# Experts of the third layer as one row of 36 items, and weight products of two later stages moved one stage ahead

**Profile.** How to read it: one execution, slowest core, us unless ns; L and a number is a source line. 1 busy time by engine, 2 the same in 40 slices (tenths; PEclk the granted TensorE clock), 3 DMA queues, 4 the chain that set the end, 5 groups by cost and what they waited for, 6 DMA issues and landing times. The chain is left out here.

```text
span 1960.5 us, 34561 instructions
## 1 busy us (share of the span) xinstructions
PE 1591.2 (81%) x12217; PEld 1053.6 (54%) x12274; DVE 1228.3 (63%) x4228; ACT 825.5 (42%) x1760; POOL 628.1 (32%) x766
## 2 busy tenths in 40 slices
PE   3368667898779897656999799979867878999888
PEld 1147433464447787644343376745545645677555
DVE  6868546674379899444666233337848875898531
ACT  2232245376236786742455443315643400333322
POOL 4604121540024535304641000024212125777121
PEclk8677777899879999877999799879988978999989
DMA  2000000420036767604320000023110000000000
GB/s 87 0 12 1 10 30 16 115 69 12 7 129 218 290 227 276 227 23 121 92 68 19 18 1 0 1 63 81 47 63 1 1 1 1 3 2 2 2 1 22
DMA packets 81332, 115.59 MB, mean 59 GB/s; under 512 B 8464, under 2 KB 62608, under 8 KB 80400
## 3 DMA queue, kind: packets, MB, share of 16 engines
q0 software_dynamic: 18432, 67.38, 9.7%
q1 hardware_dynamic: 60144, 44.90, 8.4%
q10 hardware_dynamic: 2592, 1.18, 0.3%
HBM read 88.85 MB, written 1.05 MB: 46 GB/s over the span
## 5 line engine op out<-in xcount | busy, mean ns | idle before, releaser
L2671 POOL DMA_INDIRECT f_rows<-tree_table,f_index x128 | 128.8, 1006 | 183.5 <-PE f_ps_y L2872 80.9
L82 POOL TENSOR_TENSOR rstd<-moments,shared_sb 128x12 f32<-128x12 f32 (+3 forms) x22 | 4.6, 207 | 476.1 <-DVE moments L66 476.0
L2872 PE MATMUL f_ps_y<-f_rows,shared_sb 128*128 128x128 f32 x1024 | 127.3, 286 | 32.6 <-ACT f_rows L2944 32.6
L2944 ACT ACTIVATE f_rows<-f_rows,f_low_act 128x128 f32<-128x128 f32 x512 | 153.0, 387 | 0.8
L2872 PEld LDWEIGHTS f_ps_y<-f_rows,shared_sb 128*128 128x128 f32 x1024 | 122.5, 200 | 38.6 <-ACT f_rows L2944 35.4
L1695 ACT ACTIVATE x_probs<-x_ps_z 128x768 f32<-128x768 f32 (+1 forms) x128 | 117.5, 918 | 57.2 <-PE x_ps_z L1554 42.0
L2771 DVE CUSTOM_DVE_ANT_0 f_rows<-f_rows,f_xn 128x128 f32<-128x128 f32 x512 | 111.1, 287 | 22.7 <-DMA f_rows<-tree_table,f_index 22.7
L1380 DVE TENSOR_REDUCE x_minus_max<-x_ps_s 128x4 f32<-128x1024 f32 x64 | 78.1, 1225 | 63.2 <-PE x_ps_s L1554 63.1
L2188 ACT ACTIVATE f_hT<-f_ps_h,weights 128x512 f32<-128x512 f32 x72 | 48.6, 685 | 72.0 <-PE f_ps_h L2123 70.2
L2123 PE MATMUL f_ps_h<-f_xnT,weights 128*128 128x512 f32 x144 | 76.3, 658 | 3.0 <-ACT f_hT L2188 3.0
L2135 PEld LDWEIGHTS f_ps_y<-weights,f_hT 128*128 128x128 f32 x576 | 70.3, 193 | 14.3 <-issue 12.6
(11 more groups left out here) (673 smaller groups left out, 4147.8 us busy)
## 6 DMA issues: line engine op xcount, KB each, us to landing
x_queries<-x_pieces SPq DMA_DIRECT2D x96, 64.0 KB, 2.1
x_keys<-x_pieces SPq DMA_DIRECT2D x84, 64.0 KB, 2.1
a_queries<-a_pieces SPq DMA_DIRECT2D x48, 64.0 KB, 2.1
weights<-w_L_ffn SPq DMA_DIRECT2D x1, 2953.5 KB, 11.0
a_keys<-a_pieces SPq DMA_DIRECT2D x42, 64.0 KB, 2.1
weights<-w_L_ffn SPq DMA_DIRECT2D x1, 2449.0 KB, 9.8
weights<-w_L_ffn SPq DMA_DIRECT2D x1, 2176.0 KB, 9.8
f_rows<-tree_table,f_index POOLq DMA_INDIRECT x128, 6.0
```

Source lines behind the costliest of these rows:

```text
L2671: pool.indirect_dma_start(rows[:, place(u, j), tree, :], None, g.tree_table, bass.IndirectOffsetOnAxis(index[:, u % 2, low, j * TREES + tr ...
L2872: last = pe.matmul(ps_y[:, u % SUMS, j, :], g.ident, rows[:, place(u, j), tree, OUT + f * D:OUT + (f + 1) * D], start=False, stop=(low, j, ...
L2944: last = a.activation(row, row, ACT.Copy, scale=low_act[:, u % 3, j * TREES + tree, f:f + 1])
```

**Timings so far.**

| what | value |
|---|---|
| median of three runs (range) | 1955.61 us (1953.25 to 1962.5) |
| profiled execution: its time, its span | 1962.35 us, 1960.5 us |
| TensorE, weight loads, VectorE, ScalarE, GpSimd busy | 1591.2, 1053.6, 1228.3, 825.5, 628.1 us |
| granted TensorE clock, mean | 0.885 |
| expert stage, 1120.60 to 1165.00 us: TensorE busy, clock | 43.95 of 44.40 us, 0.88 |
| expert stage, 1165.00 to 1206.00 us: TensorE busy, clock | 39.84 of 41.00 us, 0.96 |
| expert stage, 1206.00 to 1247.00 us: TensorE busy, clock | 40.22 of 41.00 us, 0.92 |
| expert stage, 1247.00 to 1290.70 us: TensorE busy, clock | 43.07 of 43.70 us, 0.89 |
| latent attention's weight products, 1290.70 to 1302.00 us: TensorE busy, clock | 5.04 of 11.30 us, 0.50 |
| end of the block stage and start of the rotary stage, 1608.00 to 1640.00 us: TensorE busy, clock | 24.00 of 32.00 us, 0.68 |

**Task.**

```python
# L2_ffn: 8 experts, top 2, and a shared one (H = 256)
probs = softmax(flat @ router_w + router_b)
weights = zeros.at[topk_idx].add(topk_probs)              # top 2 of 8
shared_out = gelu(flat @ sw1 + sb1) @ sw2 + sb2
expert_out = gelu(flat @ rw1 + rb1) @ rw2 + rb2           # every expert for every token
x = x + shared_out + einsum('ted,te->td', expert_out, weights)
# L3_attn: the products of weights alone
k_eff = W_dq.T @ W_uq.T @ W_uk ;  v_eff = W_uv.T @ W_o.T
# L3_ffn: attention with rotary parts; Wq with Wkvb, and Wkvb with Wo, are products of weights alone
```

**Modification.** The expert stage is written out as one row of 36 items. The next turn's tokens are turned (item 1) and routed (item 3) inside the turn before. The exponential becomes a power of e on GpSimd. The router's bias is added on VectorE, and the shared expert's bias becomes a ninth row of the matrix of expert biases. Filler products stand at the stage's start. The latent attention's weight products go into items 23 to 25 of the expert stage, and the rotary stage's go into four slots of the stage ahead of it, in place of that stage's fillers.

```diff
 def layer3_latent_attention(nc, g, w):
-        with ExitStack() as psums, nc.Block() as block:
-            @block.tensor ...      # 6 products, three rounds
-            @block.vector ...      # 6 copies
+    weights = dict(w, **{n: m[:, :] for n, m in zip("qkv", g.latent_w)})
 def layer2_experts(nc, g, w):
+    ALL = TURNS * ITEMS
+    TOKENS_AT, ROUTED_AT, CHOSEN_AT = 1, 3, 5
+    MERGED_AT = (TURNS - 2) * ITEMS + 5
 # GpSimd
+            for t in range(TURNS):
+                pool.wait_ge(shifted, t + 1)
+                pool.tensor_tensor(probs[:, :, 0:E], euler[:, :, :], probs[:, :, 0:E], ALU.pow).then_inc(exped, 1)
 # VectorE
+            normalise_turn(0)
+            take_logits(0)
+            normalise_turn(1)
+            choose(0)
+            for n in range(1, ALL + 1):
+                t, e = divmod(n, ITEMS)
+                if e == 0 and t >= 1 and t + 1 < TURNS:
+                    normalise_turn(t + 1)
+                if e == ROUTED_AT + 1 and t + 1 < TURNS:
+                    take_logits(t + 1)
+                add(n - 1)
+                take_merged(n)
+                if e == ROUTED_AT + 2 and t + 1 < TURNS:
+                    choose(t + 1)
 # TensorE
-                    pe.matmul(ps_r[:, j, :], xnT[:, j * P:(j + 1) * P], w["router"], start=True, stop=False)
-                    last = pe.matmul(ps_r[:, j, :], g.ones[0:1, 0:P], w["router_b"], start=False, stop=True)
+                    last = pe.matmul(ps_r[:, j, :], xnT[:, t % 2, j * P:(j + 1) * P], w["router"], start=True, stop=True)
-                        pe.matmul(out, g.ones[0:1, 0:P], w["shared_b2"], start=False, stop=False)
-                        last = pe.matmul(out, chosenT[:, j * P:(j + 1) * P], w["expert_b2"], start=False, stop=True)
+                        last = pe.matmul(out, chosenT[:, j * P:(j + 1) * P], w["b2"], start=False, stop=True)
+            fill_wait(pe, g, ps_t[:, :], 512, 4)
             turn_tokens(0)
+            fill_wait(pe, g, ps_h[:, 0, :], 512, 3)
+            for n in range(ALL + 1):
+                t, e = divmod(n, ITEMS)
+                if n < ALL:
+                    for c in range(CH):
+                        up(CH * n + c)
+                if n == 0:
+                    route(0)
+                if e == TOKENS_AT and t + 1 < TURNS:
+                    turn_tokens(t + 1)
+                if e == ROUTED_AT and t + 1 < TURNS:
+                    route(t + 1)
+                if e == CHOSEN_AT:
+                    turn_chosen(t)
+                merge(n)
+                if n > 0:
+                    down(n - 1)
 # ScalarE
-                    if i == 1:
-                        a.wait_ge(shifted, t + 1)
-                        a.activation(probs[:, :, 0:E], probs[:, :, 0:E], ACT.Exp).then_inc(exped, 1)
 def layer3_block(nc, g, w):
+        MERGED_FROM = ITEMS.index((MLP, 0)) + 2
 # VectorE
+                if slot == MERGED_FROM:        # memset and copy of a part of Wq
+                if slot == MERGED_FROM + 4:    # copies of the products out of PSUM
 # TensorE
-                fill_wait(pe, g, ps_c[:, :], 512, 5 if mlp_at(slot) is not None else 2)
+                if MERGED_FROM <= slot < MERGED_FROM + 4:
+                    merge(slot - MERGED_FROM)
+                else:
+                    fill_wait(pe, g, ps_c[:, :], 512, 5 if mlp_at(slot) is not None else 2)
 def layer3_rotary(nc, g, w, hid, hid_stats):
-            for j in range(4):                 # 16 products in four rounds, fillers between
-            ...
-            for c in range(4):                 # 4 products, fillers between
-            ...
-                if r == 0:
-                    pe.wait_ge(w_ready, 1)
```

More of the change, by code:

```diff
@@ L1797, in layer2_attention @@
+    weights = dict(w, **{n: m[:, :] for n, m in zip("qkv", g.latent_w)})
+    attention16(nc, g, weights, "L3_attn", "a3_", 8 ** -0.5, from_x=True, causal=("mask", "mask", "maskT", "maskT"),
+                values_from_x=True)
 def layer2_attention(nc, g, w):
@@ L2043, in layer2_experts @@
     ITEMS = E + 1
-    CHUNKS = ITEMS * CH
+    ALL = TURNS * ITEMS
+    CHUNKS = ALL * CH
+    TOKENS_AT, ROUTED_AT, CHOSEN_AT = 1, 3, 5
+    MERGED_AT = (TURNS - 2) * ITEMS + 5
     with ExitStack() as ctx:
@@ L2048, in layer2_experts @@
         sem = lambda n: g.semaphore(nc, ctx, "f2_" + n)
-        xn, xnT = sb("xn", [P, TILES, D]), sb("xnT", [P, COLS])
+        xn, xnT = sb("xn", [P, TILES, D]), sb("xnT", [P, 2, COLS])
         peak, total, scratch = sb("peak", [P, TILES]), sb("total", [P, TILES]), sb("scratch", [P, 1])
-        top, chosen = sb("top", [P, TILES, 8]), sb("chosen", [P, TILES, E])
+        euler = sb("euler", [P, TILES, E])
+        top, chosen = sb("top", [P, TILES, 8]), sb("chosen", [P, 2, TILES, E])
         probs, rest = sb("probs", [P, TILES, E + 6]), sb("rest", [P, TILES, E + 6])
-        chosenT = sb("chosenT", [E, COLS])
+        chosenT = sb("chosenT", [ITEMS, COLS])
         hT = sb("hT", [P, 4, COLS])
@@ L2056, in layer2_experts @@
         ps_h, ps_y = ps("ps_h", [P, 2, COLS]), ps("ps_y", [P, 2, TILES, D])
+        ps_w = ps("ps_w", [P, 2, 512])
+        wide, narrow, values = sb("wide", [P, P]), sb("narrow", [32, P]), sb("v_eff", [32, P])
+        latent = g.weights["L3_attn"]
+        first_made, first_ready, second_made, second_ready, third_made, third_ready = (
+            sem(n) for n in ("first_made", "first_ready", "second_made", "second_ready", "third_made", "third_ready"))
         (xn_ready, xT_made, xnT_ready, routed, shifted, exped, chosen_ready, chosenT_made, chosenT_ready,
-         up_made, gelu_ready, down_made, added, steps, padded) = (
+         up_made, gelu_ready, down_made, added, stats_taken, steps, padded, ones_set) = (
             sem(n) for n in ("xn_ready", "xT_made", "xnT_ready", "routed", "shifted", "exped", "chosen_ready",
-                             "chosenT_made", "chosenT_ready", "up_made", "gelu_ready", "down_made", "added", "steps", "padded"))
+                             "chosenT_made", "chosenT_ready", "up_made", "gelu_ready", "down_made", "added", "stats_taken", "steps",
+                             "padded", "ones_set"))
         block = ctx.enter_context(nc.Block())
         per_token = lambda a: a[:, :].rearrange("p (j o) -> p j o", o=1).broadcast_to([P, TILES, E])
+        last_turn = (TURNS - 1) * ITEMS
         @block.sync
@@ L2070, in _ @@
         def _(pool):
+            pool.memset(euler[:, :, :], float(np.e)).then_inc(ones_set, 1)
+            pool.memset(chosenT[:, :], 1.0).then_inc(ones_set, 1)
+            pool.wait_ge(ones_set, 2)
+            for t in range(TURNS):
+                pool.wait_ge(shifted, t + 1)
+                pool.tensor_tensor(probs[:, :, 0:E], euler[:, :, :], probs[:, :, 0:E], ALU.pow).then_inc(exped, 1)
             invert_deviations(pool, g, TILES)
@@ L2074, in _, with normalise_turn, take_logits, choose @@
         def _(v):
[L2075 to L2079, removed]
-                v.wait_ge(routed, t + 1)
-                step(v.tensor_reduce(peak[:, :], ps_r[:, :, :], AX.X, ALU.max))
-                v.tensor_tensor(probs[:, :, 0:E], ps_r[:, :, :], per_token(peak), ALU.subtract).then_inc(shifted, 1)
+            step = Chain(v, steps)
+            def normalise_turn(t):
+                if t >= 1:
+                    v.wait_ge(xT_made, t)
+                normalise(v, g, t, xn).then_inc(xn_ready, 1)
+            def take_logits(t):
+                v.wait_ge(routed, t + 1)
+                step(v.tensor_tensor(probs[:, :, 0:E], ps_r[:, :, :],
+                                     w["router_b"].rearrange("p (o e) -> p o e", o=1).broadcast_to([P, TILES, E]), ALU.add))
+                step(v.tensor_reduce(peak[:, :], probs[:, :, 0:E], AX.X, ALU.max))
+                v.tensor_tensor(probs[:, :, 0:E], probs[:, :, 0:E], per_token(peak), ALU.subtract).then_inc(shifted, 1)
+            def choose(t):
                 v.wait_ge(exped, t + 1)
+                if t >= 2:
+                    v.wait_ge(chosenT_made, t - 1)
                 step(v.tensor_reduce(total[:, :], probs[:, :, 0:E], AX.X, ALU.add))
@@ L2086, in turn @@
                 step(v.tensor_tensor(probs[:, :, 0:E], probs[:, :, 0:E], per_token(total), ALU.mult))
-                top_two(v, step, scratch, probs, top, rest, chosen)
+                top_two(v, step, scratch, probs, top, rest, chosen[:, t % 2, :, :])
                 v.sem_inc(chosen_ready, 1)
[L2089 to L2114, removed]
+            def add(n):
+                t, e = divmod(n, ITEMS)
+                v.wait_ge(down_made, n + 1)
+                if e > 0:
+                    v.wait_ge(added, n)
+                if e < E:
+                    for j in range(TILES):
+                        last = v.scalar_tensor_tensor(tiles_of(g.x, t, j), ps_y[:, n % 2, j, :], chosen[:, t % 2, j, e:e + 1],
+                                                      tiles_of(g.x, t, j), ALU.mult, ALU.add)
+                else:
```

(202 more changed lines are left out.)

8 lines of the change are left out of this document (1 added, 7 removed).

**Outcome.** The kernel now needs 1.7% less time.

The changed kernel takes 1921.94 us in the median of four runs (1918.95 to 1930.8), beside 1958.79 us for the kernel before on the same chip (1953.25 to 1962.5). The ratio on record is 0.983, with a 95% interval of 0.980 to 0.9859; the two medians lie 36.9 us apart, which is 1.9%. The profiled execution took 1924.43 us, its span is 1922.6 us and its mean granted clock 0.888, against 1960.5 us and 0.885.

The account below looks back on a forecast made before the run. TensorE was taken to bound the expert stage, busy about 40 of a turn's 41 us. Savings of 18 + 4 + 10.5, given as 32 us, take 1955.6 to 1924 us, between 1911 and 1940.

Parts of the forecast that it names:

- 18 us in the expert stage: Expert stage: 4.5 us a turn saved over four turns, from routing, shared expert's bias, edge waits and slow clock.
- 4 us at the latent attention: Latent attention: its products, 5.8 us with nothing else running, cost TensorE about 2 us inside the expert stage.
- 10.5 us at the rotary stage: Rotary stage: 15 us before the first transpose won, less 3 for a colder TensorE and 1.5 for copies.
- The routing without its bias: Expert stage, turn's end: about half of the 4.1 us routing goes, 2.0 us a turn.
- The slow clock at a turn's edge: Expert stage: up products behind the routing take 3.41 us against 1.98; 0.5 of 1.4 us a turn won.
- the power on GpSimd is off the path: Expert stage: the exponential as a power on GpSimd delays nothing, its result having more than an item's time.
- Its products among the items: Latent attention's products, moved inside the expert stage, cost TensorE about 2 us there.
- the 15 us: Rotary stage's head: first scaled tokens ready at about 1621.3, first transpose only at 1636.58; 15 us.
- The 4.5 us given back: Against the rotary stage's 15 us: 3 us for a colder TensorE and 1.5 us for the copies.
- the copies on VectorE: Rotary stage's copies, moved into a stage that VectorE nearly fills, give back 1.5 us.
- a colder TensorE at the rotary stage: Rotary stage: without the products and fillers that warmed it, TensorE gives back 3 us.
- The strongest way to a slower kernel: Expert stage's row at the lower clock throughout: 51 us lost, ending at 1975 us; slower by over 0.5% given 0.02.

Follow-up runs that it names:

- the kernel of four turns: Kernel before with only the router's bias moved to VectorE and the shared expert's bias made a ninth row, four turns kept: 1938.72 us, ratio 0.9905.

**Why the time came out near the forecast though two of its steps missed.**

The forecast was 1924 us, 32 us below the 1955.6 us then known, from 18 us in the expert stage, 4 us at the latent attention (5.8 less 2 for its products among the items) and 10.5 us at the rotary stage (15 less 4.5); exactly added, the three are 32.5. Measured were 1921.94 us, which is 36.9 us less than the 1958.79 us of the kernel before in its runs on the same chip.

The main cause is in the expert stage, whose window fell from 178.81 to 152.11 us. TensorE bounds it, as the forecast had it: 173.80 of the 178.81 us were busy. About two thirds of the gain are the biases. With the biases alone taken off TensorE, and everything else as before, the kernel took 1938.72 us (1957.63 before) and the stage 160.16 us, 18.7 less. With the biases alone put back into the changed kernel, it took 1943.3 us and the stage 169.84 us, 17.7 more. The row of 36 items carries the rest, 8 to 9 us, the fillers at its start and the latent attention's products included: with the biases gone in both kernels, the row took TensorE's idle time in the stage from 4.3 to 0.6 us and its up and down products from 148.2 to 142.2 us. The two parts add up: 18.7 and 9.0 are 27.7, and together they gave 26.7.

- The step that failed is the size of the expert stage: 18 us less 2 for the products, where 26.7 were measured with the products in it. Two of its terms were too small. The routing without its bias was put at half, 2.0 us a turn less; but its 4.1 us had been run at the lower clock level, and 0.95 us was left, 3.1 less. The slow clock at a turn's edge was put at 0.5 us a turn; the up and down products of the stage fell from 150.2 us in all to 142.2, 2.0 a turn, as the granted clock of the whole stage went from 0.89 to 0.99. The clock needed both parts of the change: with the biases alone taken off it was 0.94, and with the row alone, the biases put back, 0.94 too. In the row, about 8 of the 17.7 us that the biases cost are up and down products slowed behind them, the other 9.5 their own instructions; in the kernel of four turns those products account for only 2.0 of the 18.7 us.
- The clock fell although, by the profile, TensorE was never idle. With the biases back in the row, 40 us in which TensorE was busy throughout ran partly at a clock of 0.73 and partly at 0.93; the same four up products took 1.88 us ahead of the bias products and 3.78 behind them, which are the upper and the lower of the clock's two levels (2.4 and 1.2 GHz). The Trainium skill says in "TensorE: Matmul & The Clock Gate", section "What's actually happening", that a monitor sets the clock by how busy TensorE has been. By the busy time that the profile counts, 12.00 of 12.00 us in the window at 0.73, the clock should have stayed up here; the measurement decides. The bias products are not the only ones behind which it fell: with them gone and the four turns kept, four up products still took 3.76 and 3.45 us at the first two edges, behind products of 9x128 and 128x8 elements.
- That the power on GpSimd is off the path held, and more: in the row it is worth nothing that shows. It takes 5.4 us there, with the result in time; with the exponential back on ScalarE, and its table loads, the stage was 152.28 us against 152.11. The Trainium skill's page "ScalarE: Activation LUTs", section "What ACT_TABLE_LOAD costs", puts such a load at about 1283 ns, and the trace of the kernel before shows 1283 ns. What it costs the kernel is a matter of who waits: ScalarE was busy for 65 of the 152 us.
- The latent attention came as forecast. The way from the last addition to its first step fell from 9.70 to 3.96 us, 5.7 us for 5.8. Its products among the items, put at 2 us, cost 2.5: in the changed kernel's trace the three items that hold them last 5.64, 4.19 and 4.34 us from up product to up product, against 4.67 us for an item with the same transposes as the first of them and 3.50 for a plain one.
- At the rotary stage the 15 us were right: its head fell from 18.22 to 3.34 us. The 4.5 us given back were wrong in their place. The forecast named the copies on VectorE (1.5 us) and a colder TensorE at the rotary stage (3 us). The rotary stage lost 1.3 us (230.70 against 229.42 us), but the last part of the block stage lost 6.5 us, and not to the copies: the change had put 16-column weight products in the place of the fillers, and the clock there fell from 0.83 to 0.61. With the fillers kept beside the products, the copies unchanged, that part took 41.80 us at a clock of 0.86 where it had taken 47.36, and only 0.9 us more than the 40.86 before.
- The strongest way to a slower kernel, a row of items at the lower clock level throughout, did not come: the row runs at 0.99.

So an underrated expert stage (10.7 us more than forecast) paid for an underrated loss around the rotary stage (7.8 us where 4.5 had been put). That the total came near was in part luck: two misses of opposite sign, and stages ahead of the changed ones that ran 3.1 us longer in the profiled execution, while the changed windows add up to about 40.8 us less.

**What to carry to other kernels.**

Where TensorE bounds a stage, price a small product twice, as here the bias products: by its own time (9.5 us) and by the clock of the products behind it (about 8 us), and give such sums to an engine with time to spare. Where fillers hold TensorE's clock up, do not count on weight products put in their place to do so; here the clock fell from 0.83 to 0.61. Keep the fillers beside them and read the granted clock of that window. Before moving an exponential to another engine, see whether anyone waits for the engine that has it.

**What the runs showed of the hardware that had not been expected.**

The clock fell to its lower level while the profile counts TensorE busy without a gap, behind products of 1x8, 8x128 and 1x128 elements. Five fillers in each of four slots made TensorE's own work shorter: 21 instructions more, 7.2 us less busy (32.28 against 39.52). A power of 128x32 elements took GpSimd 5.43 us, where 128x4 had taken 1.01 us and 128x14 2.58 us in the same kernels, so that over these sizes its time went about with the elements.
